# Tokens of all images in one row: tiles of 512 with chunks of 128, and attend moved ahead of fc1's third product in the first slots

### What does this kernel compute?

```
x = x + circular_column_convolution(gn(x) + position) + bias        # depthwise, 56 taps along h
x = x + block(gn(x))                                                # tokens = the 3136 pixels of an image

def block(xs):                       # xs: (tokens, 96)
    xn  = layernorm(xs) * ln_g + ln_b
    mid = silu(xn @ fc1_w + fc1_b) @ fc2_w + fc2_b                   # 96 -> 384 -> 96
    q, k, v = split(xs @ qkv_w)                                      # 8 heads of 12
    q, k = q / |q|, k / |k|
    attn = sum over the image's tokens of k^T v                      # 12x12 per head, per image
    o = 0.5 * v + (1 / pi) * q @ attn;   o = o / |o|
    return (o + mid) @ proj_w + proj_b
```

### What was edited?

All images of a core are seen as one row of 12,544 tokens (`tokens` is `x1` with its last two axes as one). A tile is 512 tokens, 4 chunks of 128; that makes 24 whole tiles and one of 256 tokens (2 chunks). `NT` is 25 and the slots are 0 to 24. The first tile of the last image is tile 18 (`TAIL`, before 21); the tail has again eight tiles in batches of 3, 3 and 2, of which the last is the half one.

Tiles 6, 12 and 18 hold tokens of two images: 64, 128 and 192 tokens of the earlier one. For them `second_norm` (ACT) is issued once for each image, `attend` and `accumulate` run once for each image with a wait on `s_acc` between, with the masking (`a_bd`) of the finished image between the two accumulations, and the query is made with each image's own `w_qa`. In tiles 6 and 18 a chunk is split at row 64, so one more product is issued there in `attend` and in `query`. Operations on the last tile take its width (`width(n)`, `chunk_count(n)`).

The opening's statistics stay at 448 pixels (`PIXELS`). The steps left to the slots have new places: the way back of image 3 has every third place instead of every fourth, and the group norms' closing steps begin at places 15, 40 and 64 instead of 18, 44 and 76. Image 2 is stored in two parts and image 3 in seven.

In the slots in which no output is transposed (0 to 9) `attend` stands ahead of fc1's third group on PE. The order of the other engines is as before.

```diff
-PAIR = 2
-TOK = PAIR * S
 CH = 4
+TOK = 128
 TILE = CH * TOK
-TPI = L // TILE
-NT = B * TPI
+TOKENS = B * L
+NT = -(-TOKENS // TILE)
...
+def width(n):
+    return min(TILE, TOKENS - TILE * n)
...
+def images_of(n):
+    low, high = TILE * n, TILE * n + width(n)
+    return [(i, max(low, L * i) - low, min(high, L * (i + 1)) - low)
+            for i in range(image_of(low), image_of(high - 1) + 1)]
...
+def ends(n):
+    return [i for i in range(B) if last_tile(i) == n]
...
+def rows_of(n, i):
+    low, high = next((low, high) for image, low, high in images_of(n) if image == i)
+    return [(k, max(low - TOK * k, 0), min(high - TOK * k, TOK)) for k in range(chunk_count(n)) if TOK * k < high and TOK * (k + 1) > low]
...
-TAIL = NT - TPI
+TAIL = first_tile(B - 1)
...
-    (gn_steps("mid", 1), 18, 1),
+    (gn_steps("mid", 1), 15, 1),
     (quads(["back"], 2), 22, 2),
     (stats("mid", 2), 23, 2),
-    (gn_steps("mid", 2), 44, 1),
-    (quads(["back"], 3), 50, 4),
-    (stats("mid", 3), 51, 4),
-    (gn_steps("mid", 3), 76, 1),
+    (gn_steps("mid", 2), 40, 1),
+    (quads(["back"], 3), 44, 3),
+    (stats("mid", 3), 45, 3),
+    (gn_steps("mid", 3), 64, 1),
...
 def attend(n):
     if due(n):
         pe.wait_ge(s_khat, n + 1)
         wait(pe, s_norm, done(n + 1 + LAG_A))
-        wait(pe, s_acc, n)
-        for k in range(CH):
-            mm = pe.matmul(p_a, k_hat[:, C * k:C * k + C], kv[:, n % 2, k, C:2 * C],
-                           start=(k == 0), stop=(k == CH - 1))
-        mm.then_inc(s_a, 1)
+        for number, (i, _, _) in enumerate(images_of(n)):
+            wait(pe, s_acc, sums_before(n) + number)
+            parts = rows_of(n, i)
+            for k, low, high in parts:
+                mm = pe.matmul(p_a, k_hat[low:high, C * k:C * k + C], kv[low:high, n % 2, k, C:2 * C],
+                               start=(k == parts[0][0]), stop=(k == parts[-1][0]))
+            mm.then_inc(s_a, 1)
...
                 fill(7)
+                if not queried(s - 1):
+                    attend(s - LAG_A)
                 fc1(s - LAG_QKV, 2)
                 for n in queried(s - 1):
                     out_to_channels(n)
                 fill(8)
-                attend(s - LAG_A)
+                if queried(s - 1):
+                    attend(s - LAG_A)
                 fill(9)
...
 def accumulate(n):
     if due(n):
+        for number, (i, _, _) in enumerate(images_of(n), start=sums_before(n)):
+            dve.wait_ge(s_a, number + 1)
+            wait(dve, s_acc, number)
+            if n == first_tile(i):
+                wait(dve, s_abd, i)
+                dve.tensor_copy(a_acc[:], p_a).then_inc(s_acc, 1)
+            else:
+                dve.tensor_tensor(a_acc[:], p_a, a_acc[:], ALU.add).then_inc(s_acc, 1)
+            if n == last_tile(i):
+                dve.wait_ge(s_acc, number + 1)
+                wait(dve, s_wqa_mm, i)
+                dve.tensor_tensor(a_bd[:], a_acc[:], head_mask, ALU.mult).then_inc(s_abd, 1)
```

More of the change, by code:

```diff
@@ L122, in stats @@
 def stats(norm, image):
-    return [("stats", norm, image, t) for t in range(TPI)]
+    return [("stats", norm, image, t) for t in range(QUADS)]
 def quads(kinds, image):
@@ L478, in oT_bank @@
         def oT_bank(n):
-            return p_tok if n >= TAIL and n % 2 else p_ch
+            return p_tok if n >= TAIL and (n - TAIL) % 2 == 0 else p_ch
         TAIL_PROJ_BANKS = [p_hid, p_root, p_qkv1]
@@ L532, in _ @@
             for p, (first, end) in enumerate(PIECES):
[L533 removed]
+                part = slice(PIXELS * first, PIXELS * end)
                 sp.dma_start(x1[:, 0, part], x_d[0, :, part]).then_inc(s_load0[p], 16)
@@ L548, in _ @@
             stores = 0
[L549 to L557, removed]
+            for i in range(B - 2):
+                sp.wait_ge(s_fin, last_tile(i) + 1)
+                sp.dma_start(out_d[i], x1[:, i, :]).then_inc(s_store, 16)
+                stores += 1
+            most = slice(0, TILE * TAIL - L * (B - 2))
+            sp.wait_ge(s_fin, TAIL)
+            sp.dma_start(out_d[B - 2, :, most], x1[:, B - 2, most]).then_inc(s_store, 16)
+            stores += 1
+            for n in range(TAIL, NT):
+                sp.wait_ge(*finished(n))
+                for i, low, high in images_of(n):
+                    part = slice(TILE * n + low - L * i, TILE * n + high - L * i)
+                    sp.dma_start(out_d[i, :, part], x1[:, i, part]).then_inc(s_store, 16)
                     stores += 1
@@ L667, in to_tokens @@
                     wait(pe, s_norm, n)
-                    wait(pe, s_acc, done(n - LAG_A))
-                    if due(n - LAG_FOLD - 1) and (n - LAG_FOLD - 1) % TPI == TPI - 1:
-                        pe.wait_ge(s_wqa, image(n - LAG_FOLD - 1) + 1)
-                    for k in range(CH):
+                    wait(pe, s_acc, sums_before(n - LAG_A))
+                    for i in ends(n - LAG_FOLD - 1):
+                        pe.wait_ge(s_wqa, i + 1)
+                    for k in range(chunk_count(n)):
                         mm = pe.transpose(p_tok[0:TOK, C * k:C * k + C], xs[:, n % 2, TOK * k:TOK * k + TOK], ident[0:C, 0:C])
@@ L1240, in second_norm @@
                     wait(act, s_tok, n - 1)
[L1241 to L1244 removed]
+                    for i, low, high in images_of(n):
+                        if n == first_tile(i):
+                            act.wait_ge(s_gn["mid"], i + 1)
+                        ins = nc.scalar.activation(xs[:, n % 2, low:high], tokens[:, TILE * n + low:TILE * n + high], ACT.Identity,
+                                                   bias=gn_b["mid"][:, i, :], scale=gn_a["mid"][:, i, :])
+                    ins.then_inc(s_xs, 1)
             def xn_out(n):
```

176 lines of the change are left out of this document (93 added, 83 removed).

### Where does the old version spend its time?

One profiled execution on the slowest core, in us unless ns is written; L12 is line 12 of the kernel. 1 busy time (PEld: TensorE's weight loads), 2 busy tenths in 40 slices (PEclk: granted clock), 3 DMA queues, 4 the chain that ended last, 5 costly groups with the idle time before them and its releaser, 6 DMA issues.

```text
span 382.5 us, 8662 instructions; the slowest of 8 cores (376.0 to 382.5 us)
## 1 busy us (share of the span) xinstructions
PE 350.3 (92%) x2868; PEld 289.6 (76%) x2881; DVE 306.4 (80%) x949; ACT 266.6 (70%) x607; POOL 256.7 (67%) x340
## 2 busy tenths in 40 slices
PE   6778989997998898979999998999999999998996
PEld 2555768876887687868888887888788888886852
DVE  6567566645798999976899999998988888888695
ACT  1477377425888877867878886888788888885152
POOL 8234131003588889876889886888899989987141
PEclk9665999999999999988999999999999999999699
DMA  8997000000000000000000000300000030000017
GB/s 209 243 204 173 2 4 2 2 3 2 0 3 0 1 3 2 0 0 3 0 3 0 3 0 2 127 2 3 1 3 0 3 127 2 2 2 1 2 35 216
DMA packets 3335, 13.26 MB, mean 35 GB/s; under 512 B 1228, under 2 KB 2316, under 8 KB 2604
## 3 DMA queue, kind: packets, MB, share of 16 engines
q1 hardware_dynamic: 3292, 12.72, 13.0%
HBM read 7.91 MB, written 4.82 MB: 33 GB/s over the span
## 4 chain that ended last, share of the span: by engine, by line
PE 61%; DVE 11%; issue 10%; POOL 9%; ACT 5%; DMA 2%; SPq 1%; POOLq 0%; DVEq 0%; ACTq 0%
PE p_out L779 4%; PE p_out L733 4%; PE p_tok L706 4%; PE p_ch L567 4%; PE p_hid L686 3%; PE p_out L686 3%; PE p_hid L687 3%; PE p_hid L688 3%; PE p_out L687 3%; PE p_out L688 3%; PE p_qkv L686 3%; PE p_qkv L688 3%; PE p_qkv L687 3%; PE p_root L640 2%; PE p_tok L672 2%
## 5 line engine op out<-in xcount | busy, mean ns | idle before, releaser
L461 POOL TENSOR_TENSOR hid_lo<-hid,hid_hi 128x448 fp32r<-128x448 f32 x55 | 62.2, 1149 | 0.7 <-ACT hid_hi L1282 0.5
L1275 ACT ACTIVATE hid<-p_hid,b 128x448 f32<-128x448 f32 x84 | 53.6, 638 | 7.6 <-PE p_hid L688 4.7
L1268 ACT ACTIVATE first<-p_qkv 112x192 f32<-112x192 f32 x112 | 36.7, 328 | 31.5 <-PE p_qkv L688 29.5
L1282 ACT CAST hid_hi<-hid 128x448 fp32r<-128x448 f32 x84 | 48.2, 575 | 7.1 <-PE p_out L688 6.2
L1411 POOL TENSOR_TENSOR ln_r<-ln_ve,pool_k 112x4 f32<-112x4 f32 x28 | 28.2, 1008 | 26.7 <-DVE ln_ve L997 26.1
L1420 POOL TENSOR_TENSOR xn_lo<-xn,xn_hi 96x448 fp32r<-96x448 f32 x28 | 31.8, 1136 | 10.7 <-ACT xn_hi L1252 10.6
L1013 DVE TENSOR_REDUCE ss<-first 112x32 f32<-112x384 f32 x56 | 30.6, 547 | 9.9 <-ACT first L1269 9.9
L686 PE MATMUL p_qkv<-w_qkv_lo,xn_hi 128*112 128x288 f32 x112 | 35.7, 319 | 0.0
L1269 ACT COPY first<-p_qkv 112x192 f32<-112x192 f32 x112 | 35.5, 317 | 0.0
L686 PE MATMUL p_out<-hid_lo,w_2p_hi 128*96 128x448 f32 x84 | 31.6, 377 | 3.2 <-issue 3.2
L467 POOL TENSOR_TENSOR shared<-shared,y 112x384 f32<-112x384 f32 x27 | 23.5, 874 | 16.5 <-DVE y L1054 16.5
(11 more groups left out here) (214 smaller groups left out, 1034.5 us busy)
## 6 DMA issues: line engine op xcount, KB each, us to landing
x<-in_x SPq DMA_DIRECT2D x3, 1176.0 KB, 15.3
out<-x SPq DMA_DIRECT2D x3, 1176.0 KB, 5.6
shared<-in_circ SPq DMA_DIRECT2D x2, 1176.0 KB
out<-x SPq DMA_DIRECT2D x7, 168.0 KB, 2.9
x<-in_x SPq DMA_DIRECT2D x3, 336.0 KB, 4.4
hid<-in_fc_w SPq DMA_DIRECT2D x2, 144.0 KB, 5.1
const<-in_consts SPq DMA_DIRECT2D x1, 208.0 KB, 4.7
x<-in_x SPq DMA_DIRECT2D x1, 168.0 KB, 6.2
```

What stands on the lines that cost most here:

```text
L461: ops.tensor_tensor(hid_lo[:, m], hid[:, m], hid_hi[:, m].bitcast(F32), ALU.subtract).then_inc(s_hid_lo[m], 1)
L1268: nc.scalar.activation(sqr[:, k, :], src[0:TOK, 0:2 * C], ACT.Square, scale=ROOT_SCALE)
L1275: nc.scalar.activation(hid[:, m], p_hid[:, 0:TILE], ACT.Silu, bias=b_1[:, m:m + 1]).then_inc(s_silu, 1)
L1282: nc.scalar.copy(hid_hi[:, m], hid[:, m]).then_inc(s_hid_hi, 1)
```

### How long did it take before?

| | |
|---|---|
| time, median of 2 runs (lowest to highest) | 382.74 us (382.26 to 383.22) |
| the profiled execution's own time | 384.3 us |
| span of its slowest core, core 2 | 382.5 us |
| spans of the other cores | 376.0 to 382.2 us |
| instructions of core 2 | 8662 |
| busy: PE, DVE, ACT, POOL | 92%, 80%, 70%, 67% |

### What happened to the run time?

Run time went down by 2.9%.

| | before | after |
|---|---|---|
| median (lowest to highest) | 382.93 us (381.61 to 383.84), 8 runs | 371.42 us (371.04 to 373.21), 9 runs |
| profiled execution, span of its slowest core | 384.3, 382.5 (core 2) | 372.45, 369.8 (core 0) |
| instructions of that core | 8662 | 8019 |

The ratio is 0.971 with a 95% interval from 0.9689 to 0.9732: faster by 2.9%. The time lies 1.9 us under the predicted 373.3 and inside the range, and in the forecast's own range of 369 to 376.

What follows compares the result with a forecast made beforehand. PE was taken to bound the late slots and DVE the early ones. 382.5 - 13.8 + 1.8 + 0 + 2.9 - 1.8 + 1.5 = 373.1, with 0.2 373.3 us; range 368 to 379, the forecast's own 369 to 376.

Steps and rivals of the forecast that it cites:

- The late slot: Slots 9 to 26 becoming 9 to 23: PE stays the bound, each slot grows 0.86 to 9.75 us; net -13.8 us.
- The rival in which POOL binds: Late slots: POOL's operations cost more on 128 partitions, a slot is 10.09 us; +5.1, so 378.4 us; chance 0.07.
- Slots 0 to 8: Early slots, nine before and after: DVE sets them, 0.2 us more each, +1.8 us; bounds 0 to +5.2.
- Attend ahead: Slots 0 to 9, attend issued before fc1's third product: nothing gained or lost, 0 us, from -3.7 to +5.9.
- the slower rival: Slots 0 to 9: attend ahead closes a ring through k_hat, fc1, silu and POOL; +13.5, so 386.8 us; chance 0.05.
- The tiles with two images: Tiles 6, 12, 18: PE held at the transpose by a_bd, plus extra products; +2.9 us, bounds +1.5 to +7.4.
- the rival had 4.5 us more: Two-image tiles: all three a_bd long, 377.8 us; shares chance 0.20 with the case of two further low-clock stretches.
- The group norm's closing steps: The mid norm's steps come earlier with their slots; priced at 0.
- The tail: Last tile is a half, other tiles there are larger: net -1.8 us, from -4.1 to +1.2.
- The clock: PE's low granted clock after idle waits: half a further stretch, +1.5 us, from -3.3 to +6.6.
- the opening: Start of the kernel: the statistics keep 448 pixels, so no change, 0.
- The rival with two further low stretches: Two further low-clock stretches instead of half a one, +5.1, so 378.4 us; shares chance 0.20 with three long a_bd.

### Why was the prediction right, and where it was not?

**The late slot** (9.75 predicted, 9.72 measured) came out right, term by term. PE stayed the bound: POOL had 17.64 of 19.48 us, PE 19.43. The rival in which POOL binds needed 10.09.

**Slots 0 to 8** were to grow by 1.8 and by what tile 6 adds in slot 8. Slots 0 to 7 grew from 67.3 to 69.6, so by 2.4 where 8 x 0.2 = 1.6 was summed; the size was low by a third. The reason given for it, that DVE sets these slots, fell: with DVE relieved by 4.0 us the stage gave back 0.4, and PE relieved by 4.0 gave back 0.3; by the estimates above 1.5 and 2.1 if no small operation had been held. What I took for one engine's limit I now read as a ring over several: PE waits for `k_hat` and `a_acc`, and these for operations that wait for PE. That is argued from the waits, not shown. A tie of PE and DVE, in which relieving one leaves the other, would look much the same. Part of what moves between these slots is neither: an operation of one column on DVE took 0.2, 0.9 or 2.0 us from one run to the next. What sets the stage stays open.

**Attend ahead** was put at 0, from -3.7 to +5.9, and the stages of the run without it say 0.4 us longer with it. The ring of the slower rival did not close. In the kernel before, the same edit gives 1.8 us. That is inside the bound of 3.7 that the waits for `a_acc` had set, but these mostly turned into waits for `k_hat`; the gain came in the two slots in which a held operation on DVE became short.

**The tiles with two images** are the step that failed by its mechanism. +2.9 was summed. By slots, tile 6 added 0.5 (slot 8 +2.6 where 0.2 was due, slot 9 -1.0 where 0.9 was due). Tile 12 added 1.3: slots 14 and 15 lie 3.8 over a slot of 10.05 (9.19 + 0.86), and before, slot 16 lay 2.5 over its neighbours. Tile 18 added 2.9: slots 20 and 21 lie 3.5 over 9.75, and before, slot 23 lay 0.6 over 8.89. Together +4.7. I costed `a_bd` and the extra products, and let the second part wait for PE's first part and one addition. I did not follow DVE's order ahead of that addition, so this wait of PE stood in the sum at nothing. It cost PE 1.40, 1.36 and 1.03 us. The run with DVE's addition moved shows it: against the one with the split alone, slots 14 and 20 fell by 1.3 and 0.65. The other half was right in kind: `a_bd` was long in all three tiles, for which the rival had 4.5 us more, and part of it lay under the first wait and the projection.

**What the sum had not.** The group norm's closing steps were taken as moved at no price. In the kernel before, one of them was held ahead of each of slots 5, 12 and 20: 2.16, 2.06 and 2.09 us on DVE for an operation on one column that takes 0.21 elsewhere. The timeline of DVE and POOL of the kernel before, core 2:

```profile
190.80 2.06 DVE L949 SCALAR_TENSOR_TENSOR gn_b_mid<-gn_far_mid,gn_mv_mid,gn_a_mid 96x1 f32<-96x1 f32 x1
190.91 0.84 POOL L1461 TENSOR_TENSOR shared<-first,s_q 112x384 f32<-112x384 f32 x1
191.71 2.23 POOL L461 TENSOR_TENSOR hid_lo<-hid,hid_hi 128x448 fp32r<-128x448 f32 x2
```

And of the kernel after, core 0:

```profile
185.23 1.03 DVE L1020 SCALAR_TENSOR_TENSOR gn_b_mid<-gn_far_mid,gn_mv_mid,gn_a_mid 96x1 f32<-96x1 f32 x1
185.40 0.84 POOL L1543 TENSOR_TENSOR shared<-first,s_q 128x384 f32<-128x384 f32 x1
```

After, it ends at 186.26 with POOL's at 186.24; before, it ends at 192.86, half-way through POOL's pair. At the new places the three took 0.22, 1.03 and 1.03. Slots 12 and 20 had stood +1.2 and +0.8 over their neighbours, and most of this is gone: about -2. It hid the miss at the two-image tiles; slot 5's share lies in the early slots' 2.4. The late slots, early slots, attend and the tiles with two images together were predicted at -13.8 + 1.8 + 0 + 2.9 = -9.1, and came to (80.44 - 75.46) + (156.36 - 170.55) = -9.2. That this agrees comes of errors that cancel: +0.8 in slots 0 to 7, +1.8 at the two-image tiles, -2 here, and some -0.7 that I can assign to no slot.

**The tail** shrank by 1.0 at an equal clock, where -1.8 was taken, inside the bounds.

**The clock** is the term that set the 1.9 us by which the time was better. I took +1.5; it gave about 3.6 back, against the slowest core: -2.9 in the tail, and -2.4 for the stretch in the middle of core 2, against +1.7 for the one of core 0. Where +1.5 was taken that is a miss of 5.1. Against it stand the tail (+0.8), the opening (+0.9), and +1.4 from the distance of the median to the profiled span, which was kept at 0.2 and is 371.42 - 369.8 = 1.6. That so much came back is in part the choice of the execution summed against: its core 2 had two low-clock stretches, and its 384.3 us lie 1.4 above the median of the kernel before. The prediction had both halves in hand, that the 1.01 us for `k_hat` would go and that the low clock stood behind it, and did not join them. Core 0 after, the same place as in the earlier trace rows:

```profile
340.28 0.58 PE L770 MATMUL p_tok<-first,k_hat 128*96 128x96 f32 x4
...
342.07 0.41 PE L779 MATMUL p_tok<-a_bd,w_qT 96*96 96x96 f32 x2 [0.85 <-DVE a_bd L1143]
342.81 1.39 PE L798 MATMUL p_qkv<-w_qa,xn 128*128 128x96 f32 x10 [0.33 <-ACT w_qa L1375]
```

`attend` starts without a wait and the queries run at full clock. The run with idle products in the kernel before agrees with that cause: the low clock on none of eight cores there, on four without them. The rival with two further low stretches on the slowest core did not come; there was one of 1.7 us.

### What carries over to other kernels?

Where a step becomes two halves with a handshake between, price not only the handshake but what stands ahead of the answer in the other engine's order: here 1.0 to 1.4 us each time, and moving the asker earlier gave nothing until the answerer moved too. When a wait on TensorE disappears, ask which stretch at the low clock stood behind it; when edits bring waits together, put idle products into them before judging the edit by its time. Slots in which two engines are each 96% busy need not be set by the load of either alone. And before an edit's gain is put down to what it was meant to do, look at how long the small operations beside POOL took in both traces: here such an operation, 0.2 us or 2.0, was worth as much as the edits.

### What was not expected of the hardware?

**The same waits with and without the low clock.** In slot 20 of the kernel after, every core waited 1.03 and then 1.17 us. Core 0:

```profile
289.24 0.91 PE L770 MATMUL p_tok<-first,k_hat 64*96 64x96 f32 x6 [1.03 <-DVE a_acc L1139]
...
292.19 0.80 PE L734 MATMUL p_tok<-const,xs 96*128 96x96 f32 x4 [1.17 <-DVE a_acc L1137]
292.69 0.59 PE L748 MATMUL p_qkv<-w_qkv_lo,xn_hi 128*128 128x288 f32 x1
```

Core 1:

```profile
291.27 0.52 PE L734 MATMUL p_tok<-const,xs 96*128 96x96 f32 x4 [1.17 <-DVE a_acc L1137]
291.57 0.38 PE L748 MATMUL p_qkv<-w_qkv_lo,xn_hi 128*128 128x288 f32 x1
```

Core 0 ran 3.4 us at 0.50 of the clock and core 1 at full. The tail of the kernel with the late `a_bd` is alike: waits of 0.85 and 0.32 on cores 0 and 4, and the low clock on core 0 alone. The waits in the tail of the kernel after are the same (0.85 and 0.33), and no core had the low clock there, nor in its repeat. In the run with the second buffer for the sum alone, all eight had it, behind waits of 0.86 and 0.33. So the waits bring the risk, and what decides between one core and the next, or one kernel and the next, is not shown; single stretches lasted 3.4 or 6.8 us. The Trainium skill (TensorE: Matmul & The Clock Gate, on oscillation in real kernels) has idle gaps between bursts bring the half clock back; these rows agree that they can, and that the same gap need not.

**What a small DVE operation costs beside POOL.** `a_bd` has 96 elements a partition and took 2.46 us while POOL did two subtractions of 2.50 together, and 0.25 us a few operations later; the addition from PSUM ahead of it took 0.25 with POOL busy. The one-column operations of the group norm went the same way: 2.1 us, 1.0 or 0.2. Where they were held they ended with an operation of POOL. In the kernel before, the `a_bd` at 296.14 took 0.25 us although POOL was busy: it fell on the change from one of POOL's operations to the next, at 296.15. What lets an operation through there is not shown. The Trainium skill (GPSIMD Engine Reference, the table of section 1) has the memory interface shared with VectorE for instructions with two SBUF inputs; these times agree with it, and show that the hold can last through two of POOL's operations, not only one.
